# The output store of the last feed-forward block: one transfer at the end, or one per row block behind its last addition

## The diff under test

Inside the second half of the last expert of the second call, behind the addition of each row block, SyncE waits for that addition and issues the store of this row block (128 tokens by 1024 features, 512 KB, in rows of 4 KB). The one store of the whole tile at the end is taken out; the final wait on the semaphore `ST` stays, now for 16 stores.

```diff
@@ ffn(inv), second layer @@
                             dv_m2[tc % 2] = DV.n
+                            if inv == 1 and e == NE - 1 and hlf == 1:
+                                W.wait(Sy, DV, dv_m2[tc % 2])
+                                ST.dma(Sy.dma_start(
+                                    out.rearrange("(tc p) d -> p tc d", p=128)[:, tc, :],
+                                    xv[:, tc, :]))
                         w2_guard[wb] = (PE, PE.n)
@@ end of the kernel @@
         W.wait(Sy, DV)
         W.wait(Sy, AC)
         W.wait(Sy, PE)
-        ST.dma(Sy.dma_start(out.rearrange("(tc p) d -> p tc d", p=128), xv))
         Sy.wait_ge(ST.h, ST.n)
```

## What the kernel has to compute

```python
# x: (8, 2048, 1024)
x = x + 0.5 * ffn(layernorm(x))
x = x + attn(layernorm(x))
x = x + 0.5 * ffn(layernorm(x))
return x

def ffn(x):                       # returns x + out
    h = x * rsqrt(mean(x * x) + eps) * norm_w
    vals, idx = top_k(h @ gate_w.T + gate_b, 2)
    wts = softmax(vals)
    t1 = einsum('td,efd->tef', h, mlp1_w) + mlp1_b
    act = swiglu(t1)
    y = einsum('tei,edi->ted', act, mlp2_w) + mlp2_b
    out = sum(take(y, idx) * wts)
    return x + out
```

## Where the time went without the edit

| what | us |
|---|---|
| time, two executions | 5120.94 and 5457.71 |
| time of the profiled execution | 5119.94 |
| its span on the slowest core (core 6) | 5118.9 |
| spans of the 8 cores | 5106.6 to 5118.9 |
| TensorE busy | 3894.9 (76% of the span) |
| VectorE busy | 2329.2 (46%) |
| ScalarE busy | 1044.2 (20%) |
| GpSimd busy | 887.5 (17%) |
| mean busy share of the 16 DMA engines, in tenths, in the last 8 of 40 equal slices | 3 2 3 3 1 3 3 2 |

### One profiled run, no edit

How to read it: one execution, slowest core, us unless ns; L and a number is a source line. 1 busy time by engine, 2 the same in 40 slices (tenths; PEclk the granted TensorE clock), 3 DMA queues, 4 the chain that set the end, 5 groups by cost and what they waited for, 6 DMA issues and landing times.

```text
span 5118.9 us, 50064 instructions; the slowest of 8 cores (5106.6 to 5118.9 us)
## 1 busy us (share of the span) xinstructions
PE 3894.9 (76%) x16284; PEld 1595.2 (31%) x16561; DVE 2329.2 (46%) x3847; ACT 1044.2 (20%) x1526; POOL 887.5 (17%) x694
## 2 busy tenths in 40 slices
PE   0389999999999635544676767633899999999997
PEld 0133444444444312211121212111334444444443
DVE  2453665565566523321323232334536555655654
ACT  0110110111111011004656464611101101100110
POOL 1321322231222002110000000003213222222321
PEclk9999999999999858776787887865899999999998
DMA  5213223313321056896222221222131233133132
GB/s 116 55 46 58 60 48 66 74 34 66 66 62 38 17 103 52 55 28 68 33 42 34 42 42 25 33 41 58 50 58 43 57 66 71 37 66 75 40 60 74
DMA packets 421595, 276.48 MB, mean 54 GB/s; under 512 B 255253, under 2 KB 378326, under 8 KB 421344
## 3 DMA queue, kind: packets, MB, share of 16 engines
q0 software_dynamic: 78384, 113.33, 14.3%
q1 hardware_dynamic: 267440, 138.89, 11.2%
q10 hardware_dynamic: 75520, 21.04, 6.6%
HBM read 352.95 MB, written 33.62 MB: 76 GB/s over the span
## 4 chain that ended last, share of the span: by engine, by line
PE 66%; DVE 13%; DMA 7%; issue 6%; ACT 5%; POOL 1%; SPq 1%; ACTq 0%; DVEq 0%; POOLq 0%
PE pm2f L551 18%; PE pt1ef L491 16%; PE pt1of L498 16%; DVE rz L926 4%; PE ppv L988 4%; PE pscw L966 3%; ACT arena L977 3%; DMA v_d<-vsb 2%; PE pm2f L557 1%; PE pgbf L477 1%; DMA kro_d<-kst 1%; DVE l1f L511 1%; POOL sqA L771 1%; DMA arena<-w2T 1%; DVE x_sb L310 1%
## 5 line engine op out<-in xcount | busy, mean ns | idle before, releaser
L551 PE MATMUL pm2f<-arena,acgf 128*128 128x512 bf16 x4014 | 928.7, 389 | 84.7 <-POOL acgf L532 65.2
L491 PE MATMUL pt1ef<-hbf,arena 128*128 128x512 bf16 x4020 | 965.2, 380 | 13.1 <-DMA hbf<-h_d 8.4
L532 POOL TENSOR_TENSOR acgf<-pqf,gbcf 128x512 bf16<-128x512 f32 x512 | 650.2, 1270 | 1859.5 <-DVE pqf L526 1859.5
L498 PE MATMUL pt1of<-hbf,arena 128*128 128x512 bf16 x4002 | 959.8, 380 | 4.9
L562 DVE TENSOR_TENSOR x_sb<-pm2f,x_sb 128x512 f32<-128x512 f32 x512 | 354.3, 692 | 698.8 <-PE pm2f L551 545.9
L551 PEld LDWEIGHTS pm2f<-arena,acgf 128*128 128x128 bf16 x4096 | 401.5, 100 | 628.4 <-issue 185.5
L516 ACT ACTIVATE slf<-v0f 128x512 f32<-128x512 f32 x512 | 322.6, 630 | 1322.5 <-DVE v0f L507 1322.5
L491 PEld LDWEIGHTS pt1ef<-hbf,arena 128*128 128x128 bf16 x4096 | 396.2, 98 | 527.8 <-issue 61.0
L977 ACT ACTIVATE arena<-pscw,bias_sb 128x1024 bf16<-128x1024 f32 x512 | 534.1, 1112 | 128.7 <-PE pscw L966 126.8
L498 PEld LDWEIGHTS pt1of<-hbf,arena 128*128 128x128 bf16 x4096 | 401.5, 98 | 485.3 <-issue 3.7
L511 DVE TENSOR_SCALAR l1f<-pt1of,b1o_sb 128x512 f32<-128x512 f32 x512 | 384.5, 751 | 318.9 <-PE pt1of L498 318.9
(11 more groups left out here) (142 smaller groups left out, 1758.2 us busy)
## 6 DMA issues: line engine op xcount, KB each, us to landing
hbf<-h_d SPq DMA_DIRECT2D x64, 1024.0 KB, 5.3
arena<-w1eT POOLq DMA_DIRECT2D x16, 2048.0 KB, 20.7
arena<-w1oT POOLq DMA_DIRECT2D x16, 2048.0 KB, 15.4
arena<-w2T POOLq DMA_DIRECT2D x32, 1024.0 KB, 10.9
vbq<-v_d SPq DMA_DIRECT2D x32, 520.0 KB, 7.7
arena<-kro_d SPq DMA_DIRECT2D x32, 512.0 KB, 4.0
x_sb<-x SPq DMA_DIRECT2D x1, 8192.0 KB
h_d<-hsf ACTq DMA_DIRECT2D x32, 256.0 KB, 2.6
```

The costliest lines, as they stand in the source:

```text
L491: ins = T.matmul(p_t1e[bk][:, :], w1e_b[:, dc * D + ic * 128: dc * D + (ic + 1) * 128], hbuf[hb][:, dc * 512:(dc + 1) * 512], start=(dc == ...
L498: ins = T.matmul(p_t1o[bk][:, :], w1o_b[:, dc * D + ic * 128: dc * D + (ic + 1) * 128], hbuf[hb][:, dc * 512:(dc + 1) * 512], start=(dc == ...
L532: PL.inc(G.tensor_tensor(acgv[:, ic, tt * 512:(tt + 1) * 512], pp[bk][:, :], gbc[:, :], ALU.mult))
L551: ins = T.matmul(pm[:, :], acgv[:, ic, tc * 128:(tc + 1) * 128], w2_b[wb][:, ic * 512:(ic + 1) * 512], start=(ic == 0), stop=(ic == NDC - ...
```

## On the chip

Run time stayed within half a per cent, down by 0.44%.

With the change the kernel takes 5098.24 us (median of 11 executions; 5122.71 us for 10 of the kernel before). The ratio of the two kernels is 0.9956, with a 95% interval from 0.9944 to 0.9968: faster by 0.44%, which at 5122.7 us is 22.5 us (16 to 29 us). Executions in which a die ran at a lower granted clock, as in the 5457.71 us shown before, are left out of every ratio here, and the cores of such a die out of every reading of a trace, while the two medians are of all executions.

A forecast was written before the change was run, and what follows sets the result against it. Second-layer matmuls and VectorE's additions set the pace, one row block per 1.73 us, then the single store's 25.2 us sets the end. Removing 25.2 - 4.0 = 21 us from 5120.9 gave about 5100 us, range 5083 to 5122 us.

The forecast's parts named there:

- The whole transfer lay on the path that sets the end: Kernel end: nothing computes in the 25.2 us from the single store's issue to landing, so all count toward the end.
- What stays is one small store: Behind the last addition: one 512 KB store remains, estimated at 3.5 to 4.5 us.
- the 4.0 us in the sum: Kernel end: landing time of a 512 KB load, subtracted from 25.2 us to give 21 us off the end.
- No backlog: Last row blocks: 512 KB take about 1.6 us, less than the 1.73 us between additions, so stores should not queue.
- The rival: Early stores: at half the large store's rate, a backlog eats most of the gain, about 5110 us; no separate chance given.
- Slower through contention: Last 16 row blocks: stores reading the tile stretch each by over 1.3 us, eating the 21 us; no separate chance given.
- The strongest way to end slower: Last 16 row blocks: stores slow TensorE and VectorE; even 2 us each (32 us) gives only about 5132 us.
- A gain of 21 us: Kernel end: forecast saving, 25.2 - 4.0 us, 0.4% of the time.

## Looking back

### Why the prediction was right

**The main cause.** The kernel before ended with a store of 8 MB that landed 25.4 us behind the last addition, with every compute engine idle. Issuing each row block's 512 KB as soon as it is complete puts 15/16 of the bytes under the last 26 us of matmuls, and the tail falls to 3.9 us. That is 21.5 us, and the measured gain is 22.5 us (16 to 29 us). Three measurements show that the overlap does it: with the same 16 stores all issued after the last addition the tail was 24.4 us and the time unchanged (ratio 1.0001, interval 0.9990 to 1.0013); with two stores of 4 MB it was 11.9 us and the ratio 0.9968; with 16 stores under the matmuls it is 3.9 us and the ratio 0.9956.

**The whole transfer lay on the path that sets the end.** Right. The prediction read this from the last addition, 0.18 us ahead of the issue, and the end of the span at issue + 25.2 us.

**What stays is one small store.** The prediction put 3.5 to 4.5 us on it, from loads of the same size (4.0 us) and stores of half the size (2.6 us). It was 3.9 us on the slowest core and 2.6 to 4.2 us on the eight, while most of the earlier stores landed in 2.7 us; that the 4.0 us in the sum came so close is in part luck. The Trainium skill, page "DMA: Bandwidth & Descriptors", section "Anatomy of one DMA — SWDGE (gpsimd) path", gives a fixed 2.0 us and the bytes at 436 GB/s for a transfer issued from GpSimd. By that, an estimate from the page, the small store would take 3.2 us and the large one 21.2 us. The traces, for stores issued from SyncE, have 2.7 us (median) and 23.6 to 25.6 us. The form fits with other numbers: a line through 2.7 us and the mean of 24.6 us has a fixed 1.2 us and 359 GB/s, and gives 12.9 us for 4096 KB, where the kernel with two stores had 11.8 to 13.9 us. No run here has only one core storing, so what sets the 359 GB/s isn't shown.

**No backlog.** Right, and with more room than the prediction gave it. It took 512 KB to need 1.6 us out of 1.73 us, from the large store's 25.2 us with its start and landing included. While the early stores ran, the DMA engines were busy 0.75 of the time, so a row block needed 0.75 x 1.73 = 1.3 us; at the 360 GB/s of stores that follow each other without a gap it would be 1.5 us. The rival, that small stores would run at half the rate of the large one, is out: issued back to back they ran at 360 to 367 GB/s. The mechanism it rested on is real, however, and the prediction priced it too low. It put the time at about 5110 us in that case; but at half the rate a store needs 3.15 us, the 16 need 50 us from the first issue, and with 26 us between the first and the last addition about 24.5 us stay behind the last one, which is the time of the kernel before, about 5120 us. The run with twice the bytes per row block (1024 KB every 1.73 us) shows it: the DMA share stood at 1.0 and the tail was back at 23.3 us, against 25.4 us with the old store.

**Slower through contention.** The strongest way to end slower was that stores reading the tile would stretch the work of TensorE and VectorE. They didn't: the matmuls of the last half took 27.79 us with the DMA engines idle, with one store per row block, and with two; the addition took 0.69 us each time. With the early stores added to the old store at the end the ratio was 1.0011 (0.9992 to 1.0031).

**The size against the scatter.** A gain of 21 us is not far above what executions differ by: those compared here lie between 5090.38 and 5106.85 us for the kernel after and between 5115.37 and 5124.48 us for the kernel before. In one execution of the kernel after the last stores of the eight cores were issued from 5055.4 to 5094.3 us. A single pair of these times would have put the gain anywhere from 8.5 to 34.1 us; the tail behind the last addition, read in a single trace of each kernel, shows 25.4 us against 3.9 us without that scatter.

### What to carry to other kernels

Look at what stands behind the last compute instruction: a result that is complete piece by piece should be stored piece by piece, and the gain is the old transfer time less one piece's landing, here 25.4 - 3.9 us. Before counting on it, set the bytes of a piece over the time between two pieces against the rate of the DMA engines: 512 KB every 1.73 us is 303 GB/s, which the engines kept up with (they moved about 360 GB/s when never idle), while 606 GB/s left a tail of 23.3 us, nearly the old one. The busy share of 0.75 overstates the room, because separate stores moved at about 400 GB/s and stores without a gap at about 360. The number of stores is worth nothing by itself here; only their place in time is.

### What the runs showed of the hardware that was not expected

Issuing is not always 0.33 us. With the 16 stores issued back to back the median issue took 1.24 us on SyncE. This is the row of the issues (minimum/median/maximum in ns) on core 7 of that kernel:

```profile
L1054 SPq DMA_DIRECT2D out<-x_sb x16: 350/1238/1254, 5091.3 to 5108.2; - x16
```

SyncE spent 17.83 us on issuing, and the last store landed 24.2 us after the first issue. The long issues came while earlier stores were still moving, but how long one takes does not follow from that alone. With 1024 KB per row block the DMA share stood at 1.0 or above from 5063 to 5108 us on core 2, and its issues took from 0.34 to 2.10 us. Two of them (start us, length us, engine, what):

```profile
5082.00 0.41 SPq L570 DMA_DIRECT2D out<-x_sb  x1
5086.07 2.10 SPq L570 DMA_DIRECT2D out<-x_sb  x1
```

What holds the issuing engine up, the rows don't show. It can delay work on that engine: in the kernel with twice the bytes the last addition ended at 5087.08 us, and the last store was issued only at 5093.73 us. Behind the last addition of the kernel with 16 stores at the end it cost nothing, because SyncE had no other work.

The landing time of the early stores was 2.7 us for most and up to 4.2 us for some, on every core; the last store took 3.2 to 4.2 us on seven cores and 2.6 us on the eighth. On core 2 it was 4.2 us even where the DMA engines were idle between two stores. What causes the extra 1.5 us stays open; no run was made for it.
